# The stage behind the attention: turns between products, context split by tiles, bias in the stored embedding

**Trace summary.** One profiled execution on the slowest core, in us unless ns is written; L12 is line 12 of the kernel. 1 busy time (PEld: TensorE's weight loads), 2 busy tenths in 40 slices (PEclk: granted clock), 3 DMA queues, 4 the chain that ended last, 5 costly groups with the idle time before them and its releaser, 6 DMA issues. The chain is left out here.

```text
span 4432.0 us, 102003 instructions
## 1 busy us (share of the span) xinstructions
PE 4169.9 (94%) x36439; PEld 3337.7 (75%) x36439; DVE 2896.2 (65%) x5861; ACT 2170.7 (49%) x3119; POOL 2539.3 (57%) x1027
## 2 busy tenths in 40 slices
PE   7787979999999999999999997779999999999997
PEld 3446857888888887888788886657777787787876
DVE  6463328999999998999899996644444443334433
ACT  5321117888888887888788885321111111111111
POOL 1450009999999998999999995720000043136312
PEclk7778989999999999999999998889999999999999
DMA  8555569999999999999999985730010022012100
GB/s 287 189 195 216 217 200 358 338 333 324 348 343 322 350 335 312 338 336 343 316 333 335 336 315 199 261 105 29 29 57 28 29 72 67 30 53 84 57 29 29
DMA packets 333243, 939.26 MB, mean 212 GB/s; under 512 B 40001, under 2 KB 138321, under 8 KB 263457
## 3 DMA queue, kind: packets, MB, share of 16 engines
q1 hardware_dynamic: 322016, 901.27, 59.2%
q0 software_dynamic: 11072, 36.01, 2.6%
HBM read 809.22 MB, written 127.93 MB: 211 GB/s over the span
## 5 line engine op out<-in xcount | busy, mean ns | idle before, releaser
L986 POOL TENSOR_TENSOR unit<-unit,mask 128x1920 f32<-128x1920 f32 x512 | 1962.0, 3882 | 410.0 <-DMA unit<-in_bias 331.6
L1143 DVE CUSTOM_DVE_ANT_0 unit<-score_ps,unit 128x1024 f32<-128x1024 f32 x1024 | 1247.5, 1218 | 153.4 <-PE score_ps L1007 99.6
L1084 ACT ACTIVATE unit<-unit,neg_max 128x2048 f32<-128x2048 f32 x512 | 1027.8, 2007 | 19.5 <-DVE neg_max L1158 19.5
L1022 PE MATMUL turn_ps<-eye,unit 128*128 128x128 f32 x8192 | 1000.5, 276 | 0.9 <-ACT unit L1084 0.6
L1022 PEld LDWEIGHTS turn_ps<-eye,unit 128*128 128x128 f32 x8192 | 914.4, 142 | 105.3 <-DVE probs_t L1165 30.3
L1091 ACT COPY probs_t<-turn_ps 128x512 f32<-128x512 f32 x1280 | 720.0, 584 | 363.3 <-PE turn_ps L1022 363.3
L1640 PE MATMUL ff_fp<-ff_ht,w 128*128 128x512 f32 x3072 | 769.2, 399 | 34.9 <-DVE ff_ht L1747 17.1
L1652 PE MATMUL ff_acc<-w,ff_hid 128*128 128x512 f32 x3072 | 758.7, 396 | 0.0
L1640 PEld LDWEIGHTS ff_fp<-ff_ht,w 128*128 128x128 f32 x3072 | 577.7, 189 | 179.6 <-issue 19.8
L1652 PEld LDWEIGHTS ff_acc<-w,ff_hid 128*128 128x128 f32 x3072 | 577.4, 188 | 140.3
L1007 PE MATMUL score_ps<-k_stack,q_stack 128*128 128x512 f32 x2048 | 620.5, 424 | 50.9 <-DVE part_max L1143 20.7
(11 more groups left out here) (210 smaller groups left out, 3232.2 us busy)
## 6 DMA issues: line engine op xcount, KB each, us to landing
unit<-in_bias SPq DMA_DIRECT2D x512, 1024.0 KB, 8.5
mask<-mask_dram SPq DMA_DIRECT2D x128, 512.0 KB, 6.7
q_stack<-q_dram SPq DMA_DIRECT2D x512, 64.0 KB, 4.7
k_stack<-k_dram SPq DMA_DIRECT2D x128, 256.0 KB, 7.8
mask_dram<-mask_bf SPq DMA_DIRECT2D x32, 512.0 KB, 3.8
x2t<-x2t_dram SPq DMA_DIRECT2D x16, 1024.0 KB, 7.6
q_dram<-qk_parts SPq DMA_DIRECT2D x32, 512.0 KB, 2.9
k_dram<-qk_parts SPq DMA_DIRECT2D x32, 512.0 KB, 2.7
```

The lines of the kernel that those rows point to most:

```text
L986: nc.gpsimd.tensor_tensor(unit[u][:, 0:POOLED], unit[u][:, 0:POOLED], mask[r % 2][:, 0:POOLED], ALU.add).then_inc(unit_masked, 1)
L1022: last = nc.tensor.transpose(at[:, kk * P:(kk + 1) * P], src[:, keys], keep.eye[:])
L1084: nc.scalar.activation(unit[u][:], unit[u][:], ACT.Exp, bias=neg_max[:, u:u + 1], accum_out=total[:, t, h:h + 1]).then_inc(exp_done, 1)
L1143: nc.vector.tensor_tensor_reduce(out=unit[u][:, cols], in0=score_ps[half][:], in1=unit[u][:, cols], scale=1.0, scalar=LOWEST, op0=ALU.add, ...
```

**Old kernel.**

| | before |
|---|---|
| time, median of 3 runs | 4453.73 us (4444.48 to 4453.74) |
| time of the profiled execution | 4433.68 us |
| its span | 4432.0 us |
| TensorE busy over the span | 4169.9 us (94%) |
| VectorE, ScalarE, GpSimd busy | 2896.2, 2170.7, 2539.3 us |
| mean granted TensorE clock | 0.959 |
| last work of `attend` / first load of `mix` | 2732.8 / 2735.8 us |
| last weight split of `mix` / first load of `feeds` | 2917.9 / 2923.0 us |

**Task.**

```python
emb = silu(sin_emb(timestep)) @ W_ada + b_ada
scale, shift = split(emb[:, None, :], 2, axis=-1)
x = ln(src) * (1.0 + scale) + shift
...                                    # q, k, v, masked softmax with bias: ctx
x = x + (ctx @ Wo + bo)
h = ln(x) * g2 + beta2
ff = gelu2(h @ W1 + b1) @ W2 + b2
return x + ff
```

**Modification.** In `mix` all loops over groups are unrolled. TensorE makes a group's first two products, then the turns of the group before, then the other two products. Context is split by tiles (all four feature chunks of 128 tokens at a time) and not by feature chunks, and ScalarE and VectorE take the work in a new order, the next group's split between the tiles of this one. TensorE waits for `wo` only and not for all constants; the load of `wo` is issued ahead of those of `x2`. GpSimd no longer adds `bo`. Instead `constants` loads `bo` into the upper half of a padded tile, adds it to the `ada` vectors, and transposes that sum; the rows that it becomes are the shift with which `embed` makes the stored `x2`. `keep.ada`, from which `embed` takes its transposed copy, has no bias.

```diff
 # constants
+        bo_pad, ada_bo = sb("bo_pad", [P, 2 * C]), sb("ada_bo", [P, 2 * C, B])
         loads = [
+            (bo_pad[:, C:2 * C], i.bo.rearrange("(f p) -> p f", p=P)),
...
+                nc.gpsimd.memset(bo_pad[:, 0:C], 0.0).then_inc(shifts_set, 1)
+                pool.wait_ge(shifts_set, 7)
...
-                    nc.vector.tensor_scalar(keep.ada[:, 0:C], keep.ada[:, 0:C], 1.0, None, ALU.add).then_inc(ada_ready, 1)
+                    link(nc.vector.tensor_scalar(keep.ada[:, 0:C], keep.ada[:, 0:C], 1.0, None, ALU.add))
+                    nc.vector.tensor_tensor(ada_bo[:], keep.ada[:], bo_pad[:].unsqueeze(2).to_broadcast([P, 2 * C, B]), ALU.add).then_inc(ada_ready, 1)
...
-                            nc.tensor.transpose(row_ps[1][0:2 * C, b * P:(b + 1) * P], keep.ada[:, :, b], keep.eye[:]).then_inc(ada_turned, 1)
+                            nc.tensor.transpose(row_ps[1][0:2 * C, b * P:(b + 1) * P], ada_bo[:, :, b], keep.eye[:]).then_inc(ada_turned, 1)
 # mix, SyncE
+                def load_ctx(g):
+                    want(sp, ct_low, g * GT)
...
+                def load_x2(g, t):
+                    want(sp, x3_ready, (g - 1) * GT + t + 1)
...
+                load_ctx(0)
+                for w in range(2):
+                    sp.dma_start(wo[w][:].bitcast(F32), scr.wo[w].rearrange("(c p) n -> p c n", p=P)).then_inc(wo_loaded, 16)
                 for t in range(GT):
+                    load_x2(0, t)
...
+                for g in range(NG):
+                    more = g + 1 < NG
                     if more:
+                        load_ctx(g + 1)
+                        for t in range(2):
+                            load_x2(g + 1, t)
+                    if g:
+                        store_h(g - 1)
+                    if more:
+                        for t in range(2, GT):
+                            load_x2(g + 1, t)
+                    store_x3(g)
+                store_h(NG - 1)
 # mix, GpSimd
                 for q in range(QUARTERS):
-                    residual(2 * q)
                     weights.quarter(0, q)
-                    residual(2 * q + 1)
                     weights.quarter(1, q)
 # mix, TensorE
+                def product(g, t):
+                    pe.wait_ge(ct_low, g * GT + t + 1)
+                    want(pe, x3_ready, (g - 1) * GT + t + 1)
...
+                def turn_h(g):
+                    pe.wait_ge(xn_ready, g * GT + GT)
                     for c in range(C):
+                        want(pe, h_ready, g * C + c - 1)
...
-                pe.wait_ge(consts_loaded, 16 * len(loads))
-                product(0)
-                with pe.Fori(1, NG) as g:
-                    turn_h(g - 1)
-                    product(g)
+                pe.wait_ge(wo_loaded, 32)
+                for g in range(NG):
+                    product(g, 0)
+                    product(g, 1)
+                    if g:
+                        turn_h(g - 1)
+                    product(g, 2)
+                    product(g, 3)
                 turn_h(NG - 1)
 # mix, ScalarE
+                def high(g, t):
+                    want(act, wo_ready, (g - 1) * GT + t + 1)
                     act.wait_ge(ctx_loaded, g * 16 + 16)
-                    for c in range(C):
-                        nc.scalar.copy(ct[0][:, c, :], ctx_in[:, c, :]).then_inc(ct_high, 1)
+                    nc.scalar.copy(ct[0][:, :, tok(t)], ctx_in[:, :, tok(t)]).then_inc(ct_high, 1)
...
+                for g in range(NG):
+                    deviation(g, 0)
+                    deviation(g, 1)
+                    if g:
+                        affine(g - 1)
+                    deviation(g, 2)
+                    if g + 1 < NG:
+                        high(g + 1, 0)
+                        high(g + 1, 1)
+                    deviation(g, 3)
+                    if g + 1 < NG:
+                        high(g + 1, 2)
+                        high(g + 1, 3)
                 affine(NG - 1)
 # mix, VectorE
+                def residual(g, t):
+                    if t == 0:
+                        want(dve, x3_stored, g * 16)
...
+                def normalise(g, t):
+                    if t == 0:
+                        want(dve, xn_turned, g * C)
...
+                for t in range(GT):
+                    low(0, t)
+                for g in range(NG):
+                    residual(g, 0)
+                    residual(g, 1)
+                    normalise(g, 0)
+                    normalise(g, 1)
+                    residual(g, 2)
+                    if g + 1 < NG:
+                        low(g + 1, 0)
+                        low(g + 1, 1)
+                    normalise(g, 2)
+                    residual(g, 3)
+                    normalise(g, 3)
+                    if g + 1 < NG:
+                        low(g + 1, 2)
+                        low(g + 1, 3)
```

More of the change, by code:

```diff
@@ L286, in multiply_angles @@
                     dve.wait_ge(angles_loaded, 16 * len(angle_loads))
-                    dve.wait_ge(shifts_set, 6)
+                    dve.wait_ge(shifts_set, 7)
                     link(nc.vector.tensor_copy(step_f[:], step_i[:]))
@@ L1265, in mix @@
         wo = [sb(f"wo{w}", [P, C, D], F32R) for w in range(2)]
-        bo, g2, beta2 = sb("bo", [P, D]), sb("g2", [P, C]), sb("beta2", [P, C])
+        g2, beta2 = sb("g2", [P, C]), sb("beta2", [P, C])
         ctx_in = sb("ctx_in", [P, C, GTOK])
@@ L1275, in mix @@
         op = [k.ps(ctx, f"mix_op{n}", [P, D]) for n in range(GT)]
-        consts_loaded, ctx_loaded = k.sem("mx_consts_loaded"), k.sem("mx_ctx_loaded")
+        wo_loaded, affine_loaded, ctx_loaded = (k.sem("mx_" + n) for n in ("wo_loaded", "affine_loaded", "ctx_loaded"))
         x2_loaded = [k.sem(f"mx_x2_loaded{t}") for t in range(GT)]
-        ct_high, ct_low, wo_ready, x2_ready, x3_ready = (
-            k.sem("mx_" + n) for n in ("ct_high", "ct_low", "wo_ready", "x2_ready", "x3_ready"))
+        ct_high, ct_low, wo_ready, x3_ready = (k.sem("mx_" + n) for n in ("ct_high", "ct_low", "wo_ready", "x3_ready"))
         own, var_ready, std_ready, xn_ready, xn_turned, h_ready, idle = (
@@ L1282, in mix, with want @@
         x3_stored, h_stored = k.sem("mx_x3_stored"), [k.sem(f"mx_h_stored{c}") for c in range(C)]
[L1283 to L1300, removed]
-            for c in range(C):
-                sp.wait_ge(h_ready, g * C + c + 3)
-                sp.dma_start(scr.ht[c * P:(c + 1) * P, ds(g * GTOK, GTOK)], ht[c][:]).then_inc(h_stored[c], 16)
+        tok = lambda t: slice(t * P, (t + 1) * P)
+        def want(eng, sem, count):
+            if count > 0:
+                eng.wait_ge(sem, count)
         with nc.Block() as block:
@@ L1307, in _ @@
             def _(sp):
-                load_ctx(sp, 0)
-                for t in range(GT):
[L1310 to L1314, removed]
-                    if more:
[L1316 to L1329, removed]
+                def load_ctx(g):
+                    want(sp, ct_low, g * GT)
+                    sp.dma_start(ctx_in[:], scr.ctx_t.rearrange("(c p) n -> p c n", p=P)[:, :, g * GTOK:(g + 1) * GTOK]).then_inc(ctx_loaded, 16)
@@ new lines, in load_x2, with store_x3, store_h @@
+                def load_x2(g, t):
+                    want(sp, x3_ready, (g - 1) * GT + t + 1)
+                    sp.dma_start(x2[t][:], scr.x2[g * GTOK + t * P:g * GTOK + (t + 1) * P, :]).then_inc(x2_loaded[t], 16)
+                def store_x3(g):
+                    sp.wait_ge(x3_ready, g * GT + GT)
+                    sp.dma_start(scr.x3.rearrange("(g t p) d -> g p t d", t=GT, p=P)[g], x3[:]).then_inc(x3_stored, 16)
+                def store_h(g):
+                    for c in range(C):
+                        sp.wait_ge(h_ready, g * C + c + 1)
+                        sp.dma_start(scr.ht[c * P:(c + 1) * P, g * GTOK:(g + 1) * GTOK], ht[c][:]).then_inc(h_stored[c], 16)
@@ new lines, in _ @@
+                load_ctx(0)
+                for w in range(2):
+                    sp.dma_start(wo[w][:].bitcast(F32), scr.wo[w].rearrange("(c p) n -> p c n", p=P)).then_inc(wo_loaded, 16)
+                for t in range(GT):
+                    load_x2(0, t)
+                for t, v in ((g2, i.g2), (beta2, i.beta2)):
+                    sp.dma_start(t[:], v.rearrange("(c p) -> p c", p=P), allow_slow_non_contiguous=True).then_inc(affine_loaded, 16)
+                for g in range(NG):
+                    more = g + 1 < NG
+                    if more:
+                        load_ctx(g + 1)
[7 more added lines that the diff above has]
+                    store_x3(g)
@@ L1330, in _ @@
+                store_h(NG - 1)
+                sp.wait_ge(x3_stored, 16 * NG)
                 for c in range(C):
-                    sp.wait_ge(h_stored[c], 16 * NG + 16)
+                    sp.wait_ge(h_stored[c], 16 * NG)
             @block.gpsimd
             def _(pool):
[L1335 to L1338, removed]
@@ L1340, in _ @@
```

(76 more changed lines are left out.)

**Forecast.** Bound: the cross-engine chain behind the attention. First products 10.5, seven periods 139.5 and a 13.5 us tail end the stage at about 2911.5 against 2919.3, 8 us less: 4446 us, range 4434 to 4456.

**After the run.** New time over old: 1.0027, so close to no change.

The changed kernel takes 4460.91 us (median of 17 runs, 4447.04 to 4480.69); the kernel before took 4448.88 us beside it (4438.36 to 4458.73). The ratio is 1.0027, 95% interval 1.0014 to 1.0040: slower by some 12 us, between 6 and 18.

What follows compares the result with a forecast made beforehand.

Steps and rivals of the forecast that it cites:

- GpSimd set the old pace: Stage behind the attention: GpSimd's output bias (5.05 us per four tiles) and weight splitting paced the 20.8 us groups.
- the bias addition was worth removing: Stage behind the attention: taking 8 x 5.05 us off GpSimd ends it some 50 us before the others; constants stage costs nothing.
- The new chain: Stage behind the attention: product, residual, normalise, turns, affine set the pace, about 20.4 us a group, 19.3 in the last three.
- third residual to issue of the `x3` store: In one new period: residual, deviation, high and low parts, normalise and fourth tile's add, store issued near 6.5 us.
- store, until the next residual starts: In one new period: the store lands 5.1 us after issue; only then may the next group's first residual overwrite that buffer.
- two residuals: In one new period, behind the store: two residuals on the chain, 3.4 us.
- deviation, two affine steps, last turns: In one new period: deviation 0.3, two affines 1.6, last turns 0.6 us, not hidden because of ScalarE's order.
- third product until its residual: In one new period: a TensorE product of 2.9 us closes the chain.
- The forecast's own way to end slower: Store and context transfers land 2 to 3 us later per group: period 22.5 us, time 4463 us; slower given 0.10 overall.
- The start: Start of the stage: TensorE's first product waits for weights only, not the last constants, and starts about 3 us earlier.

**Why the prediction was wrong.**

What was measured: the kernel before took 4448.88 us and the changed one 4460.91 us, ratio 1.0027 (1.0014 to 1.0040). The forecast was 4446 us against 4453.73, 8 us less.

**The main cause.** The new order on ScalarE puts the affine step of the group before behind the first two deviations of the current group. TensorE has two buffers for the turns (the transposes of the normalised tiles); it fills both and then needs that affine step before it can do the other eight turns and the group's last two products, since all stand in one queue. So it idled 5.4 to 8.8 us in each of seven groups (50.7 us in eight waits for the affine step; before, 0.2 us, with 34.4 us of waits for the normalised tiles in their place). With nothing changed but the affine step placed ahead of the deviations, that wait fell to 3.0 us, the stage from 201.8 to 157.6 us, and the kernel took 4413.68 us, 0.9928 of before. Queues that run strictly in order are what makes this possible: the Trainium skill, page "TensorE: Matmul & The Clock Gate", section "Architectural detail: the array is 16× 32×32, not 1× 128×128", says so of ScalarE and VectorE, and the trace agrees (the affine step had its input by 2891.6 us and ran at 2898.8).

**GpSimd set the old pace, and the bias addition was worth removing: right in part.** The forecast said that taking the bias addition off GpSimd would shorten the groups, and put the moved bias at no cost elsewhere. No such cost shows in the runs. With the bias part alone on the old order the kernel took 4432.07 us, ratio 0.9967, and the stage was 8.9 us shorter. The forecast never priced it alone, so it could not see that the new order was to pay 23.5 us for it.

**The new chain was found, and its period was mis-sized: this is the step that failed.** The forecast walked one period of the new order, ScalarE's late affine step and the store wait included, and made it 20.4 us while GpSimd works and 19.3 us behind that, just below the 20.8 us of before. Measured were 23.3 to 26.0 us in the first five periods and 21.1 and 20.7 us in the last two. The same terms, from the trace after, for one period (2881.32 to 2905.56) and for all seven (a residual is the add that joins a tile's product and `x2`; the forecast's shorter last three periods are put into the first row):

| term | forecast, us | measured, us | forecast x7 | measured x7 |
|---|---|---|---|---|
| third residual to issue of the `x3` store | 6.5 | 7.0 | 42.2 | 45.9 |
| store, until the next residual starts | 5.1 | 6.6 | 35.7 | 44.1 |
| two residuals | 3.4 | 3.7 | 23.8 | 25.6 |
| deviation, two affine steps, last turns | 2.5 | 2.6 | 17.5 | 18.5 |
| third product until its residual | 2.9 | 4.3 | 20.3 | 29.9 |
| sum | 20.4 | 24.2 | 139.5 | 163.9 |

Seven such periods took 163.9 us (2783.5 to 2947.4) where 139.5 were forecast: 24.4 us too little, and with them the sign. The third product (9.6 us) and the store (8.4 us) are most of it.

- *The product at half clock: 1.4 us of this period, 0.7 to 1.8 us of the others.* The forecast took 2.9 us from a product of before that ran at a granted clock of 1.00. Before, TensorE idled 3.2 to 5.5 us in each group too, but its sixteen turns came next and ran through slow clock (0.50 and then 0.58 in that group, 3.7 us in all). In three of seven groups this let the product behind them start at 1.00; in the other four it too started slow (0.50 to 0.77), so the 2.9 us came from a favourable group. The new order puts only eight turns between the wait and a product, and the product ran at 0.52 for its first 2.9 us, and at 0.50 to 0.81 in the other six groups. With the wait gone the same 24 matmuls took 5.85 us in place of 7.08. This is an error of the forecast rather than a loss against the kernel before: TensorE's products took 5.6 us more in all, its turns 5.7 us less.
- *The store: 1.5 us of this period, 0.2 to 2.3 us of the others.* Its 5.1 us was the median of before, where the next load of context, 1 MB, was issued some 8 us behind it, when it had landed. In the new order that load follows 3.0 to 5.0 us behind. That the load slowed the store is not shown: with the load 3.0 us behind but GpSimd's weight loads over, the next residual started 5.4 us after the issue. With the store cut into tiles, each waited for alone and the first two issued earlier, the wait of 18.3 us was gone, the stage took 178.8 us and the kernel 4433.0 us (0.9968). The forecast's own way to end slower was transfers landing 2 to 3 us later, 22.5 us a period and 4463 us. That this price lies 2 us from the measured 4460.91 is in part luck: the store makes up 8.4 of the 24.4 us missing.
- *VectorE beside GpSimd: 0.5 us, as far as is known.* In this group one normalised tile took 1.34 us and the next 0.64, where the forecast had 0.75; with GpSimd done the same step took 0.55 us. The Trainium skill, page "SBUF — State Buffer", section "Who interferes with whom", says that a VectorE instruction with two inputs from the state buffer contends with a GpSimd instruction that reads there. On that the traces agree for the low parts, which have two such inputs: two of them took 1.91 us with GpSimd at its weights and 1.29 us when it was done. A normalised tile has only one such tile as input, and no run took its 1.34 us apart.

**The start: right, a little small.** The forecast let TensorE's first product wait for its weights only and no longer for all constants, and start 3 us earlier. It starts 13.3 us behind the first load, not 15.3: 2 us earlier.

**The baseline.** With more runs the kernel before took 4448.88 us, not 4453.73, so 4446 us would have been a gain of 3 us. The measured 4460.91 us lies outside the range of 4434 to 4456 even so. The range counted on a new period never much above the old one, though the walk had shown five engine hand-overs and a transfer in series in it.

**What to carry to other kernels.**

Where a stage's work is reordered across engines, look on every in-order queue for a step that frees a buffer, and ask which later work it now stands behind. Here one misplaced pair of lines on an engine that was busy for a quarter of the stage turned a gain of 0.7% into a loss of 0.3%. When a new period is summed from old rows, take transfers and TensorE work from rows with the same neighbours and from more than one group, and if all terms lie in series, that alone says the overlap has been lost. Test the parts of a combined change apart: here the simple part gained, and the elaborate one lost as it was first ordered and gained more than the simple one once a single step was moved.

**What the runs showed of the hardware.**

The granted clock can recover during turns alone. Before, behind 5.4 us without any TensorE work, the turns ran at a granted clock of 0.50 and 0.58, and the product after them at 1.00 from its start. Windows of the kernel before, columns as above; the last two are the first 2.9 us of products in two later groups:

```profile
2823.20:2828.60 5.40, 0.00 (x0) 0.00 (x0) 4.92 (x12) 2.14 (x5) 2.94 (x5) 0.69 0.80 253
2828.70:2830.60 1.90, 1.90 (x8) 1.55 (x8) 1.90 (x2) 1.21 (x3) 1.82 (x2) 0.50 1.09 395
2830.60:2832.40 1.80, 1.70 (x9) 1.45 (x8) 1.80 (x3) 1.36 (x3) 1.08 (x3) 0.58 0.67 253
2832.50:2835.40 2.90, 2.90 (x12) 2.36 (x13) 0.00 (x0) 0.85 (x2) 2.11 (x3) 1.00 0.77 265
...
2852.52:2855.42 2.90, 2.90 (x7) 2.32 (x8) 0.00 (x0) 0.44 (x1) 1.88 (x2) 0.50 0.83 232
2874.18:2877.08 2.90, 2.90 (x10) 2.35 (x9) 0.00 (x0) 0.96 (x2) 2.08 (x3) 0.60 0.77 264
```

So cheap work placed behind an unavoidable wait can take the slow stretch on itself, though not in every group: the product started at 1.00 in three of seven and at 0.50 to 0.77 in the other four. That the old kernel gained by it is read from these rows, and no run took it apart.
